# Post-norm attention plus a two-layer local transformer on eight cores: residual loads, rotations, tables and casts of a step moved, and the last residual's addition on GpSimd

## The edit

- XF, which holds the feed-forward's residual, is loaded at slots 8 and 14 of a step, not both at slot 2.
- In the second layer GpSimd adds the first norm's output (XO) to XF before the product's groups are added; it also issues XO's loads. `dve_last` no longer adds it, and `dve_out` waits for GpSimd's sum.
- The rotations start one slot earlier (7 and 15). The tables' load goes from SyncE's to ScalarE's queue.
- The casts of layer 1's W1 (`pool_w1`, DRAM to DRAM) are issued in steps 0 to 5 after the step's first feed-forward product, not in steps 1 to 6 right away.
- ScalarE's two small operations of the last norm come two score tiles later, and in `dve_core` one `dve_last` comes after `over_sums(3)`.

```diff
@@ -412,8 +412,11 @@
     pool_w2(k, e, 0)
     for g in range(-1, NATT):
-        if 1 <= g <= 6:
-            for d in range((g - 1) * 2, min(DCH, g * 2)):
+        if 0 <= g <= 6:
+            e.wait_ge(s("w1m"), HCH * (g + 1))
+        if 0 <= g <= 5:
+            for d in range(g * 2, min(DCH, g * 2 + 2)):
                 pool_w1(k, e, 1, d)
         if g == 6:
             e.wait_ge(s("qk"), 8 * NW)
@@ -421,11 +424,20 @@
             pool_qkv(k, e, 1)
             e.wait_ge(s("wo"), 4 * NW)
             pool_wo(k, e, 1)
+        if g == NW:
+            pool_xo(k, e, 0)
+            pool_xo(k, e, 1)
+        if g >= NW:
+            for j in range(5):
+                pool_add(k, e, 8 * (g - NW) + j)
         if g + 2 < NATT:
             e.wait_ge(s("wo"), 4 * (g + 2))
             e.wait_ge(s("xs3"), 48 * (g + 2))
             pool_xbf(k, e, g + 2)
+        if g >= NW:
+            for j in range(5, 8):
+                pool_add(k, e, 8 * (g - NW) + j)
         if g == 7:
             e.wait_ge(s("w2m"), 8 * NW)
@@ -494,6 +506,29 @@
     e.wait_ge(s("b2s"), 16)
     e.dma_start(out=k.W2R[HLAST:HLAST + 3, (HCH - 1) * DM:HCH * DM],
                 in_=k.scr_b2[:, 16 * l:16 * (l + 1), :].rearrange("a p c -> a (p c)")).then_inc(s("c2"), 16)
+def pool_xo(k, e, m):
+    s = k.s
+    n, half = divmod(m, 2)
+    if m >= 2:
+        e.wait_ge(s("xoa"), m - 1)
+    e.dma_start(out=k.XO[:, half * 512:(half + 1) * 512],
+                in_=k.scr_x0[n * 128:(n + 1) * 128, half * 512:(half + 1) * 512]
+                ).then_inc(s("xol%d" % half), 16)
+def pool_add(k, e, m):
+    s = k.s
+    n, half = divmod(m, 2)
+    xh = k.XF[:, (n % 2) * DM + half * 512:(n % 2) * DM + (half + 1) * 512]
+    e.wait_ge(s("xfl%d" % (n % 2)), 16 * (n // 2 + 17))
+    e.wait_ge(s("xol%d" % half), 16 * (n + 1))
+    e.tensor_tensor(xh, xh, k.XO[:, half * 512:(half + 1) * 512], ALU.add).then_inc(s("xoa"), 1)
+    if m + 2 < 64:
+        pool_xo(k, e, m + 2)
 def pool_xbf(k, e, a):
@@ -525,7 +560,7 @@
                 e.dma_start(out=k.scr_a[l, 0:1, :].rearrange("o (p c) -> (o p) c", p=32), in_=k.ZROW[:, :]
                             ).then_inc(s("zs"), 16)
         if t == 24:
-            sp_tables(k, e, 0)
+            load_tables(k, e, 0)
         e.wait_ge(s("gap"), t + 1)
         c = (t % GRING) * DM
         e.dma_start(out=k.scr_x0[t * 128:(t + 1) * 128, :], in_=k.XG[:, c:c + DM]
@@ -578,7 +613,7 @@
                         ).then_inc(s("w1l%d" % sl), 16)
-def sp_tables(k, e, a):
+def load_tables(k, e, a):
     s = k.s
     w = a % NW
@@ -602,19 +637,6 @@
                 ).then_inc(s("xfl%d" % (n % 2)), 16)
-def sp_xo(k, e, m):
-    s = k.s
-    n, half = divmod(m, 2)
-    if m >= 64:
-        return
-    if m >= 2:
-        e.wait_ge(s("xoa"), m - 1)
-    e.dma_start(out=k.XO[:, half * 512:(half + 1) * 512],
-                in_=k.scr_x0[n * 128:(n + 1) * 128, half * 512:(half + 1) * 512]
-                ).then_inc(s("xol%d" % half), 16)
 def sp_block_out(k, e, f, sb):
     s = k.s
@@ -624,9 +646,6 @@
         e.wait_ge(s("xf"), 2 * n + 2)
         e.dma_start(out=k.scr_x1[n * 128:(n + 1) * 128, :], in_=src).then_inc(s("xfs%d" % (n % 2)), 16)
     else:
-        m = 2 * (n - 32)
-        sp_xo(k, e, m + 2)
-        sp_xo(k, e, m + 3)
         e.wait_ge(s("fin"), n - 31)
         e.dma_start(out=k.out[(n - 32) * 128:(n - 31) * 128, :], in_=src).then_inc(s("xfs%d" % (n % 2)), 16)
     if sb < 2:
@@ -638,14 +657,8 @@
     f, a = g, g + 1
     ffn, att = f >= 0, a < NATT
     for c in range(HCH):
-        if att and a > 0 and c == 0:
-            sp_tables(k, e, a)
-        if ffn and c == 2:
-            sp_xf(k, e, 4 * f)
-            sp_xf(k, e, 4 * f + 1)
-        if f == NW and c == 3:
-            sp_xo(k, e, 0)
-            sp_xo(k, e, 1)
+        if ffn and c in (8, 14):
+            sp_xf(k, e, 4 * f + (c - 8) // 6)
         if ffn and c % 2 == 1:
             sp_w1(k, e, f * DCH + c // 2 + 2)
     if att:
@@ -1111,6 +1124,8 @@
 def act_slot(k, e, a, c):
     s = k.s
     w = a % NW
+    if c == 0 and a > 0:
+        load_tables(k, e, a)
     if c == 1:
         for j, b in ((0, 6), (2, 4)):
             e.wait_ge(s("tr"), 4 * a + j + 1)
@@ -1181,6 +1196,8 @@
             if f >= NW and grp % 2 == 1:
                 act_last(k, e, f, grp // 2)
+    late = [fill_at(i) for p, i in order]
     for pos, (p, i) in enumerate(order):
         n = p * nt + i
         lo = 0 if w > 0 else 128 * i
@@ -1192,8 +1209,10 @@
         e.activation(k.AEX[:, (tb + n) % 3, :, lo:512], src[:, :, lo:512], AF.Exp).then_inc(s("ex"), 1)
         if p > 0 and i == 2:
             sums(p - 1)
-        last_norms(fill_at(i))
-    last_norms(3)
+        if pos >= 2:
+            last_norms(late[pos - 2])
+    last_norms(late[-2] + late[-1] + 3)
     sums(3)
     last_norms(23)
     last_norms(6)
@@ -1427,10 +1446,10 @@
             e.wait_ge(s("av"), tile_base(a))
         e.tensor_copy(k.VL[:, (w % 2) * 4 + t, :, 0:3:2, :],
                       k.ps(4 + c % 2).rearrange("p (a h d) -> p a h d", h=2, d=64)).then_inc(s("ve"), 1)
-    if 8 <= c <= 11:
-        rotate(c - 8)
-    if 16 <= c <= 19:
-        rotate(c - 12)
+    if 7 <= c <= 10:
+        rotate(c - 7)
+    if 15 <= c <= 18:
+        rotate(c - 11)
     if 3 <= c <= 6:
         sums(c - 3)
     if 11 <= c <= 14:
@@ -1448,7 +1467,9 @@
     n = 4 * f + sb
     xh = k.XF[:, (n % 2) * DM + half * 512:(n % 2) * DM + (half + 1) * 512]
     e.wait_ge(s("w2m"), 8 * f + grp + 1)
-    if half == 0:
+    if f >= NW:
+        e.wait_ge(s("xoa"), 2 * (n - 32) + half + 1)
+    elif half == 0:
         e.wait_ge(s("xfl%d" % (n % 2)), 16 * (n // 2 + 1))
     e.tensor_tensor(xh, k.ps(4 + half), xh, ALU.add).then_inc(s("xf"), 1)
@@ -1463,12 +1484,9 @@
     i = 4 * (f - NW) + sb
     m = 2 * i + half
     xh = k.XF[:, (i % 2) * DM + half * 512:(i % 2) * DM + (half + 1) * 512]
-    e.wait_ge(s("xf"), 8 * f + grp + 1)
-    e.wait_ge(s("xol%d" % half), 16 * (i + 1))
-    e.tensor_tensor(xh, xh, k.XO[:, half * 512:(half + 1) * 512], ALU.add).then_inc(s("xoa"), 1)
     if half == 0 and sb > 0:
         dve_norm(k, e, i - 1)
-    e.wait_ge(s("xoa"), m + 1)
+    e.wait_ge(s("xf"), 8 * f + grp + 1)
     if i > 0:
         e.wait_ge(s("fag"), i)
     e.bn_stats(k.FST[:, half * 6:(half + 1) * 6], xh).then_inc(s("fst"), 1)
@@ -1552,8 +1570,12 @@
     last = len(order) - 1
     outs(3)
     gather(3)
-    outs(12)
+    ended = fill.done(12)
+    for grp in ended:
+        dve_out(k, e, f, grp)
     over_sums(3)
+    for grp in ended:
+        dve_last(k, e, f, grp)
     outs(11)
     residual(0, last + 1)
     residual(1, last + 2)
```

## The computation

```python
x = layernorm(x + attention(x))                # one head of 64, causal
x0 = x
for l in range(2):                              # _layer
    h = shift_token(x)                          # upper half of the columns one token later
    q, k, v = split(h @ wqkv[l], 3)             # 8 heads of 64
    q, k = rotary_xpos(l2norm(q) * qs, l2norm(k) * ksc)
    x = x + local_attention(q, k, v) @ wo[l]    # windows of 512, each sees the one before
    h = layernorm(shift_token(x)) * lg + lb
    a, g = split(h @ w1[l] + b1[l], 2)          # 1024 -> 2 x 2730
    x = x + (a * gelu(g)) @ w2[l] + b2[l]
out = layernorm(x0 + x)
```

## The kernel as it stood

| | |
|---|---|
| median of 3 runs | 3233.16 us (3229.44 to 3573.88) |
| the profiled execution | 3227.91 us, its span 3226.3 us |
| spans of the 8 cores | 3183.2 to 3226.3 us |
| TensorE matmul busy | 2872.0 us, 89% |
| VectorE, ScalarE, GpSimd busy | 52%, 40%, 7% |
| TensorE busy in 1000 to 1200 us (first layer) | 191.02 of 200 us, clock 0.99 |
| TensorE busy in 2400 to 2600 us (second layer) | 183.50 of 200 us, clock 0.98 |
| chain of work that ended last | PE 60%, DVE 14%, issue 9%, DMA 8%, ACT 6% |

### One profiled run, no edit

How to read it: one execution, slowest core, us unless ns; L and a number is a source line. 1 busy time by engine, 2 the same in 40 slices (tenths; PEclk the granted TensorE clock), 3 DMA queues, 4 the chain that set the end, 5 groups by cost and what they waited for, 6 DMA issues and landing times.

```text
span 3226.3 us, 47317 instructions; the slowest of 8 cores (3183.2 to 3226.3 us)
## 1 busy us (share of the span) xinstructions
PE 2872.0 (89%) x14797; PEld 1302.2 (40%) x15088; DVE 1669.9 (52%) x2959; ACT 1305.3 (40%) x1942; POOL 224.0 (7%) x257
## 2 busy tenths in 40 slices
PE   5767579999999999999899898989989898989998
PEld 3322234444444444444344343434344343434443
DVE  4676635454554536354445356464545555464543
ACT  3545434344343534353534244343524334343521
POOL 6341100000000000000000100000000000000000
PEclk8898689999999999999999999999999999999999
DMA  6699743746555554636563754334353534335353
GB/s 145 161 158 159 152 124 120 169 128 153 136 141 136 144 137 137 141 128 157 139 164 127 189 151 120 126 111 163 110 167 117 158 115 125 132 113 163 114 170 107
DMA packets 240545, 452.28 MB, mean 140 GB/s; under 512 B 75526, under 2 KB 125062, under 8 KB 240304
## 3 DMA queue, kind: packets, MB, share of 16 engines
q1 hardware_dynamic: 157392, 371.91, 35.1%
q0 software_dynamic: 70608, 59.75, 15.3%
q10 hardware_dynamic: 12304, 17.58, 1.9%
HBM read 408.00 MB, written 106.27 MB: 159 GB/s over the span
## 4 chain that ended last, share of the span: by engine, by line
PE 60%; DVE 14%; issue 9%; DMA 8%; ACT 6%; ACTq 1%; DVEq 1%; SPq 1%; POOL 0%; POOLq 0%
PE ps L718 14%; PE ps L717 13%; PE ps L741 11%; PE ps L760 9%; DMA sb_W1X<-scr_w 4%; DMA sb_XO<-scr_x 3%; PE ps L859 3%; PE ps L896 3%; ACT sb_AEX L1192 2%; PE ps L872 2%; DVE sb_MXT L1661 1%; DVE sb_T L1387 1%; DVE sb_RAW L1381 1%; DVE sb_U L1331 1%; DVE sb_OU L1513 1%
## 5 line engine op out<-in xcount | busy, mean ns | idle before, releaser
L718 PE MATMUL ps<-sb_H,sb_W1X 128*128 128x512 bf16 x2688 | 1031.2, 384 | 28.6 <-DVE sb_U L1331 18.5
L717 PE MATMUL ps<-sb_H,sb_W1X 128*128 128x512 bf16 x2532 | 971.0, 384 | 36.4 <-DMA sb_W1X<-scr_w 33.2
L741 PE MATMUL ps<-sb_W2R,sb_U 128*128 128x512 bf16 (+1 forms) x2709 | 682.7, 381 | 10.4 <-issue 6.8
L1331 DVE SCALAR_TENSOR_TENSOR sb_U<-ps,sb_CP,sb_GEL 128x512 bf16<-128x512 f32 x352 | 261.8, 748 | 813.9 <-ACT sb_GEL L1090 813.7
L1090 ACT ACTIVATE sb_GEL<-ps,sb_CP 128x512 f32<-128x512 f32 x352 | 241.0, 687 | 809.5 <-PE ps L718 795.0
L717 PEld LDWEIGHTS ps<-sb_H,sb_W1X 128*128 128x128 bf16 x2688 | 265.6, 99 | 375.7 <-issue 82.1
L718 PEld LDWEIGHTS ps<-sb_H,sb_W1X 128*128 128x128 bf16 x2688 | 265.6, 99 | 308.2 <-issue 13.6
L741 PEld LDWEIGHTS ps<-sb_W2R,sb_U 128*128 128x128 bf16 (+1 forms) x2816 | 243.7, 98 | 358.9 <-issue 137.8
L760 PE MATMUL ps<-sb_QKVW,sb_HT 128*128 128x512 bf16 x1533 | 362.6, 380 | 6.5 <-ACT sb_HT L1117 6.1
L1192 ACT ACTIVATE sb_AEX<-ps 128x1024 bf16<-128x1024 f32 (+3 forms) x312 | 299.3, 987 | 86.7 <-PE ps L872 85.9
L1546 DVE TENSOR_TENSOR sb_AEX<-sb_AEX,sb_MASK 128x256 bf16<-128x256 bf16 (+1 forms) x312 | 112.3, 363 | 280.6 <-ACT sb_AEX L1192 278.8
(11 more groups left out here) (131 smaller groups left out, 2771.6 us busy)
## 6 DMA issues: line engine op xcount, KB each, us to landing
sb_W1X<-scr_w SPq DMA_DIRECT2D x160, 1024.0 KB, 5.3
sb_XR<-scr_x SPq DMA_DIRECT2D x64, 512.0 KB, 7.7
scr_a<-sb_XR SPq DMA_DIRECT2D x64, 512.0 KB, 5.1
sb_XF<-scr_a SPq DMA_DIRECT2D x64, 512.0 KB, 7.7
scr_w<-w POOLq DMA_DIRECT2D x40, 512.0 KB, 33.9
sb_XG<-x SPq DMA_DIRECT2D x32, 512.0 KB, 10.2
scr_x<-sb_XG SPq DMA_DIRECT2D x32, 512.0 KB, 9.7
sb_XBF<-scr_x POOLq DMA_DIRECT2D x64, 256.0 KB, 9.1
```

The source lines that it names most:

```text
L717: e.matmul(k.ps(b), k.W1X[:, w0:w0 + 128], rhs, start=(dc == 0), stop=(dc == DC - 1))
L718: i = e.matmul(k.ps(b + 1), k.W1X[:, w0 + 2048:w0 + 2176], rhs, start=(dc == 0), stop=(dc == DC - 1))
L741: i = e.matmul(k.ps(4 + half), k.U[0:rows, c * 512 + sb * 128: c * 512 + (sb + 1) * 128], k.W2R[0:rows, c * DM + half * 512: c * DM + (hal ...
L1331: e.scalar_tensor_tensor(out=k.U[0:wd, c * 512:(c + 1) * 512], in0=k.ps(2 * (c % 2), 512, wd), scalar=k.cp("b1a%d_%d" % (f // NW, c), wd), ...
```

## A guess before measuring

TensorE was taken to bound the kernel, through its idle time and clock. Terms of 50, 12, 8 and 15 us summed to 85, of which 80 were counted: 3153 us, 8 times in 10 between 3120 and 3192.

## On the chip

Faster: a run takes 4.0% less time than it did.

The changed kernel takes 3101.02 us (median of 4 runs, 3098.7 at the least), against 3231.56 us for the kernel before: ratio 0.9596, 95% interval 0.9574 to 0.9618, so 4.0% faster, about 130 us. The prediction, 3153 us in 3120 to 3192, had the direction and missed the size: the gain is 130 us where 80 were forecast.

The account below looks back on a forecast made before the run.

Parts of the forecast that it names:

- the attention core: Second layer's scores: ScalarE's later small operations should take some 12 us off the 23.2 us waited for the exponentials.
- The turn of a step: Second layer, between steps: taking XO off the path of VectorE and TensorE should give back 50 of 59 us.
- The first layer: Wait for W1X at line 717, 33.2 us: casts behind the product and later XF loads give 15 us back.
- The step from the cores to the slowest core: Whole kernel: of 85 us summed, 80 were counted, since another core may become the slowest.
- The small terms: Waits not shown in the profile: the earlier rotations and later `dve_last` shorten them by 8 us.
- GpSimd's addition: Second layer, XO into XF: about 1.2 us a half; the last block's read-out delayed by 2.5 us at most.
- the strongest contrary case: Last block: late XF load, serial additions hold transposes as before, casts delay loads; about 3200 us, within 2% (chance 0.29).
- The clock after the turn of a step: Second layer: some eight matmuls after each turn take 0.63 us against 0.384 on average; 2 us a turn, 14 in all.

## Looking back

### Why the gain was forecast with the right cause and too small

The measured gain is 130 us, from 3231.56 to 3101.02 us; 80 were forecast. The main cause is that the first norm's output (XO) and its addition left VectorE's path behind the second feed-forward product: that part alone makes the kernel before 67 us faster (ratio 0.9793). The step of the forecast that failed is its term for the attention core, the stage from the first scores to the first output projection: 12 us were counted there, and the stage gave about 31. Point by point:

- **The attention core was mis-sized, and it is the largest miss.** The forecast took the later place of ScalarE's small operations to save 12 of the 23.2 us that the scores waited for the exponentials, and counted nothing else in this stage. The second layer's core stage fell from 47.4 to 43.0 us on average, over seven steps 31 us. Two causes are shown. With ScalarE's operations put back it takes 45.3 us, not 42.7 (medians): 2.6 us a step, 18 us in all. The lighter VectorE gives the rest: with the addition on GpSimd and nothing else changed, the stage takes 45.1 us, against 48.1 with only XO's loads moved and VectorE still adding. Two signs were passed over. The stage waited for other releasers too, in the same view 8.0 us for the attention's output (`sb_OT`) and 4.9 for the copy of the sums (`sb_OU`). And the first layer ran the same matmuls in 41.9 us where the second took 47.3; that difference times seven steps, 38 us, would have bounded what the stage could give.
- **The turn of a step (the end of one and the start of the next) was sized well, for a reason that is only partly right.** The forecast took 50 of 59 us for the end of the wait for XO: VectorE stood 6.48 us for the load, TensorE's transposes then 3.84 us, and the next product for U, which VectorE makes. The part alone gives 7.2 us a step there, 50 us over seven. But the forecast tied the load to VectorE's own previous addition, which frees its half of the buffer, and took the addition's move as the cure. In the step shown that half was free at 2535.22 us; its load was issued 6.8 us later, behind four stores of 512 KB, and took 15.5 us to land. With only the loads moved out of SyncE's queue, and VectorE still adding, VectorE's wait for XO falls from 43.7 to 0.9 us, and 6.3 of the 7.2 us a step come back. That kernel gains 39 us.
- **The first layer was taken at half.** 15 us of a wait of 33.2 us for the weights W1X were counted. Putting the casts back to the step's start costs 25 us in the two runs that agree (18 us over the cores' medians of the first layer's steps), and the wait is 4.6 us in the changed kernel. The cause was right, with one part too many: the moved XF loads, named beside the casts, have no share that shows; with them put back the first layer's steps are unchanged (1176.6 to 1180.3 us against 1177.3 to 1180.3).
- **The step from the cores to the slowest core had the wrong sign.** The forecast took 5 us off, since another core might become the slowest. In the profiled executions the median core gains 113 us (3206.9 to 3093.6) and the slowest 127 (3226.3 to 3099.4), for the cores came closer together: their first-layer sums spread over 21 us before and over 3 us after.
- **The small terms** were 8 us for the earlier rotations and the later `dve_last`. The rotations put back cost 11 us, of which 8 are found in the steps; `dve_last` was not tried alone.
- **GpSimd's addition was sized well, its delay was not.** The estimate of 1.2 us for half of a 128x1024 addition became 1.286 us. The delay of VectorE's read-out was put at 2.5 us at most; in the second layer VectorE waits for GpSimd 34.1 us in 13 times, 5.1 us at the longest. Little of that reaches TensorE, which waits 4.3 us in two times for that read-out, and in the step shown VectorE is done 4.1 us before the transposes. So the strongest contrary case, that the additions in series would hold up TensorE as long as before, did not come. A cost that the forecast left out did: the projection stage before the norm's transposes grew from 22.3 to 23.2 us, some 6 us in all. It is 22.9 with the addition alone and stays at 22.3 with only the loads moved, so the addition on GpSimd brings it.

The parts measured one by one, 67, 18, 25 and 11, sum to 121 of the 130 us. Each was taken at another neighbour (one on the kernel before, three on the changed one), and the 18 and the 11 are 23 and 18 by the ratios, so the sum is 121 to 133 us and leaves no gap that these runs could show. Which of the remaining small parts (the tables' queue, the later `dve_last`) gives anything is open.

The Trainium skill, GPSIMD Engine Reference, section "Elementwise — side-by-side cycle accounting", puts a two-input float32 addition of 2048 elements at 1.96 times VectorE's time. This case agrees in kind: 1286 ns on GpSimd against 691 ns on VectorE at 512 elements, 1.86 times. The slower engine is the right one here, since it adds before the product's end and not after it.

### What to carry to other kernels

Work that needs only data loaded long before belongs ahead of the product whose result it is added to; then even an engine that takes twice as long can do it at a small price (here some 6 us of waits at the norm, with 28 us gained all the same). Compare a stage with its twin that has less work beside it (here the second layer's core with the first's, 47.3 against 41.9 us) before sizing a term by one row of waits: the row names one releaser, the twin gives the ceiling. And before blaming the engine that frees a buffer, look at what stands ahead of the load in its queue: 39 us of the gain here were a load issued behind four stores, and 25 us casts issued when the next weights were due.

### What the runs showed of the hardware

**GpSimd and VectorE can hold each other up.** VectorE's groups in 1960 to 3050 us (busy us, mean ns, idle before), one line before, and after the same line and one that reads PSUM:

```profile
L1387 DVE TENSOR_TENSOR sb_T<-sb_RAW,sb_TAB 128x512 f32<-128x512 f32 x48 | 33.2, 692 | 12.3 <-DVE sb_RAW L1381 12.3
```

```profile
L1406 DVE TENSOR_TENSOR sb_T<-sb_RAW,sb_TAB 128x512 f32<-128x512 f32 x48 | 35.8, 747 | 12.7 <-DVE sb_RAW L1400 12.7
...
L1474 DVE TENSOR_TENSOR sb_XF<-ps,sb_XF 128x512 f32<-128x512 f32 x48 | 32.8, 684 | 30.0 <-POOL sb_XF L529 25.4 <-PE ps L754 4.5
```

The mean of line 1406, whose inputs both lie in SBUF, rose by 55 ns, and so did that of line 1400, the rotation's product just ahead of it (681 to 736); the one that reads PSUM (line 1474) stayed (680, 684). The means hide what happens: of the 96 operations of the two lines six are longer, by 0.4 to 1.3 us, and the other 90 are as before. Each of the six ran into a GpSimd addition that had begun before it or within 0.2 us of its start, and ended some 0.55 us after that addition did. Four others met an addition too and took 0.68 us as before; one of these additions took 1.73 us itself. One of the six:

```profile
2343.94 1.29 POOL L529 TENSOR_TENSOR sb_XF<-sb_XF,sb_XO 128x512 f32<-128x512 f32 x1
2344.35 1.43 DVE L1406 TENSOR_TENSOR sb_T<-sb_RAW,sb_TAB 128x512 f32<-128x512 f32 x1 [0.24 <-DVE sb_RAW L1400]
```

VectorE's read-outs (line 1474), with one input in PSUM, overlapped seven of GpSimd's additions on this core and took 676 to 693 ns all the same. The Trainium skill, SBUF — State Buffer, section "SBUF: two separate sides", says that VectorE and GpSimd take turns on a shared pair of ports, for a VectorE operation with two SBUF inputs among others, and that the one that starts first keeps them for its whole instruction; the trace agrees. Here it cost 5.3 us of VectorE's time in the two groups (96 times 55 ns).

**The clock after the turn of a step.** TensorE's granted clock before, at a turn of a step in the second layer (window, us, TensorE's busy us, then the other engines, clock, DMA share, GB/s):

```profile
2561.00:2562.00 1.00, 1.00 (x13) 1.00 (x11) 0.74 (x2) 0.00 (x0) 0.00 (x0) 0.50 0.94 209
2566.70:2569.70 3.00, 3.00 (x8) 1.03 (x7) 1.04 (x2) 0.58 (x1) 0.00 (x0) 0.50 1.00 315
```

A granted clock of 0.50 is the lower of its two levels, 1.2 GHz, 1.00 the upper, 2.4 GHz. TensorE had stood 3.84 us ahead of the first stretch and 2.64 us ahead of the second. In the first, the 32 transposes took 3.21 us; after the change, at the upper level, they take 1.95. In the second, matmuls that took 0.38 us took 0.63 us and followed each other at 0.43 us in place of 0.22. So by these rows the lower clock cost about 3 us at this turn: 1.3 us in the transposes and eight times 0.21, 1.7 us, in the matmuls. The forecast took 2 us a turn, for the matmuls alone. After the change the same place has no gap, and over 2100 to 2900 us the granted clock reads 1.00, against 0.98 before, on the core shown, while all 8 cores work.
